# Six heads' weight folding moved behind the batch loop, early loads and split normalisation at the stage borders, unused TensorE products in three pauses

## What was changed

- Heads are folded 4, 2, 2 and 2 in the four turns of the batch loop, and six behind it, between the last shared FFN's products. The stores of zeros and the loads of the first expert weights move to earlier heads.
- The raw expert weights have three buffers instead of two, so a whole expert is loaded in the first stage.
- In the combine each tile of 128 rows is added, normalised and transposed by itself; before, the four tiles went through each step together.
- The loads of wqc, wvo and kvs for the attention are issued by SP (wqc already in the combine), where ACT issued them as the attention began.
- The last FFN's batch 0 is normalised and transposed within the attention's last batch, as the attention does for its own coming batches, and the first weight group is loaded within the attention into xT of batches 1 and 2, which are no longer read, and one further buffer. The transposes of batch 1 in the last FFN come one unit later.
- PE runs products that nothing reads: 3 of 128x512 fp32 zeros before the first loads are in, 12 transposes of the identity ahead of the second expert tile, and 8 transposes before each tile's wait in the combine.

The diff, cut to its core (similar re-indexing by `hs` and `b0` elsewhere is left out):

```diff
@@ -250,6 +251,9 @@
     MIX = 1
+
+    HEADS = [range(0, 4), range(4, 6), range(6, 8), range(8, 10), range(10, H)]
+    STEP = [b for b, hs in enumerate(HEADS) for _ in hs]
...
@@ -434,10 +438,14 @@
                     load_x(b + 1, s_x)
-                if h >= 6 and h < 6 + E:
-                    store_zeros(h - 6)
-                if h in (12, 13):
-                    expert_load(sp, e_raw, s_eraw, d["w13_e"], d["w2_e"], h - 12)
+                if 4 <= h < 8:
+                    store_zeros(2 * (h - 4))
+                    store_zeros(2 * (h - 4) + 1)
+                if h == 8:
+                    expert_load(sp, e_raw, s_eraw, d["w13_e"], d["w2_e"], 0)
+                if h == 9:
+                    expert_load(sp, e_raw, s_eraw, d["w13_e"], d["w2_e"], 1)
+                    expert_load(sp, e_raw, s_eraw, d["w13_e"], d["w2_e"], 2)
                 if h + 1 < H:
...
@@ -455,10 +463,10 @@
+            nc.gpsimd.memset(zeros[:, :], 0.0).then_inc(s_id, 1)
             nc.gpsimd.memset(keep.ident[:, :], 0.0)
             nc.gpsimd.memset(ones1[:, :], 1.0)
-            nc.gpsimd.memset(zeros[:, :], 0.0).then_inc(s_zero, 1)
             for j in range(8):
...
@@ -642,14 +652,16 @@
                 hidden(f, 2)
-                wc_out(h + 2)
+                wc_out(hs[len(hs) // 2])
                 silu(f, 4)
                 hidden(f, 3)
-                prepared(h + 2)
-                wc_out(h + 3)
+                prepared(hs[len(hs) // 2])
+                if len(hs) == 4:
+                    wc_out(hs[3])
                 silu(f, 5)
                 hidden(f, 4)
-                prepared(h + 3)
+                if len(hs) == 4:
+                    prepared(hs[3])
                 hidden(f, 5)
...
@@ -668,9 +680,17 @@
                 hidden(f, p - 2)
+                if p == 4:
+                    wc_out(HEADS[B][0])
+                    prepared(HEADS[B][0])
                 silu(f, p)
+            wc_out(HEADS[B][1])
             hidden(f, 4)
             hidden(f, 5)
+            prepared(HEADS[B][1])
+            for h in HEADS[B][2:]:
+                wc_out(h)
+                prepared(h)
...
@@ -1021,9 +1043,15 @@
                 hidden_low(f, p - 1)
+                if p == 4:
+                    folded_low(HEADS[B][0])
             hidden_low(f, 5)
+            folded_low(HEADS[B][1])
             for t in range(NT):
                 take(f, t)
+                if t > 0:
+                    folded_low(HEADS[B][1 + t])
+            folded_low(HEADS[B][5])
...
@@ -1045,9 +1073,13 @@
                 upto(pe, s_plo, h)
-                upto(pe, s_s8, h // 4)
-                if h % 4 < 2:
-                    upto(pe, s_lo, 4 * (h // 4))
+                b = STEP[h]
+                if b < B:
+                    upto(pe, s_s8, b)
+                else:
+                    pe.wait_ge(s_place, 1)
+                if h < HEADS[b].start + 2:
+                    upto(pe, s_lo, 4 * b)
                 for t in range(Q3):
...
@@ -1152,27 +1184,32 @@
+            pe.wait_ge(s_id, 1)
+            for n in range(3):
+                nc.tensor.matmul(psG[:, :], zeros[:, 0:P], zeros[:, :], start=True, stop=True)
             pe.wait_ge(s_w0, 32)
-            pe.wait_ge(s_id, 1)
+            pe.wait_ge(s_id, 2)
             for w in range(2):
             for b in range(B):
-                f, h, more = b - 1, 4 * b, b + 1 < B
+                f, hs, more = b - 1, HEADS[b], b + 1 < B
                 scores(f)
                 gate(f, 0)
-                folded(h)
+                folded(hs[0])
                 up(f, 0)
-                folded_query(h)
+                folded_query(hs[0])
                 if more:
                 gate(f, 2)
-                folded(h + 1)
+                if len(hs) == 4:
+                    folded(hs[1])
                 up(f, 2)
-                folded_query(h + 1)
+                if len(hs) == 4:
+                    folded_query(hs[1])
                 if more:
...
@@ -1181,14 +1218,16 @@
                 up(f, 3)
-                folded(h + 2)
+                folded(hs[-2] if len(hs) == 4 else hs[1])
                 bad_sum(b)
                 gate(f, 4)
-                folded_query(h + 2)
+                folded_query(hs[-2] if len(hs) == 4 else hs[1])
                 up(f, 4)
-                folded(h + 3)
+                if len(hs) == 4:
+                    folded(hs[3])
                 gate(f, 5)
-                folded_query(h + 3)
+                if len(hs) == 4:
+                    folded_query(hs[3])
                 up(f, 5)
...
@@ -1209,20 +1248,31 @@
             pe.wait_ge(s_hot, 1)
-            pe.wait_ge(s_plo, H)
             chosen = both[:, :, :].rearrange("p t e -> p (t e)")
                 gate(f, p)
+                if p == 3:
+                    folded(HEADS[B][0])
+                if p == 5:
+                    folded(HEADS[B][1])
                 up(f, p)
+                if p == 3:
+                    folded_query(HEADS[B][0])
+                if p == 5:
+                    folded_query(HEADS[B][1])
             for t in range(NT):
                 down(f, t)
+                if t > 0:
+                    folded_query(HEADS[B][1 + t])
+                folded(HEADS[B][2 + t])
+            folded_query(HEADS[B][5])
 def expert_raw(sc):
-    return ([sc.sb(f"e_raw{i}", [P, KD * HE]) for i in range(2)],
-            [sc.sem(f"e_raw_loaded{i}") for i in range(2)])
+    return ([sc.sb(f"e_raw{i}", [P, KD * HE]) for i in range(3)],
+            [sc.sem(f"e_raw_loaded{i}") for i in range(3)])
...
@@ -1234,7 +1284,7 @@
     src = w13[m, e, :, :, :] if m < 2 else w2[e, :, :, :]
-    sp.dma_start(raw[n % 2][:, :].rearrange("p (k n) -> p k n", k=expert_piece(m)[0]), src).then_inc(s_raw[n % 2], 16)
+    sp.dma_start(raw[n % 3][:, :].rearrange("p (k n) -> p k n", k=expert_piece(m)[0]), src).then_inc(s_raw[n % 3], 16)
...
@@ -1295,8 +1345,8 @@
             load(1, 1)
-            for n in range(2, 5):
-                sp.wait_ge(s_wlo, n - 1)
+            for n in range(3, 6):
+                sp.wait_ge(s_wlo, n - 2)
                 expert_load(sp, raw, s_raw, w13, w2, n)
...
@@ -1461,6 +1509,8 @@
             incoming(0, 0, 0)
+            for n in range(12):
+                nc.tensor.transpose(psD[0][:, 0:P], keep.ident[:, :], keep.ident[:, :])
...
@@ -1555,8 +1606,6 @@
             def _(sp):
-                if first is None:
-                    ffn_load_group(sp, raw, s_raw, w13, w2, 0, NJ)
                 with sp.Fori(1, NG) as g:
...
@@ -1571,23 +1620,24 @@
             def split_hi(a, g, par, m):
-                a.wait_ge(s_raw[m], 16 * g + 16)
-                nc.scalar.activation(split_dst(par, m)[:, 0, :], raw[m][:, :], ACT.Copy, scale=SC).then_inc(s_whi, 1)
+                if isinstance(g, int) and g == 0:
+                    a.wait_ge(s_early[m], 16)
+                else:
+                    a.wait_ge(s_raw[m], 16 * g)
+                src = early[m] if isinstance(g, int) and g == 0 else raw[m][:, :]
+                nc.scalar.activation(split_dst(par, m)[:, 0, :], src, ACT.Copy, scale=SC).then_inc(s_whi, 1)
                 v.wait_ge(s_whi, 3 * g + m + 1)
-                nc.vector.scalar_tensor_tensor(split_dst(par, m)[:, 1, :], raw[m][:, :], SC, split_dst(par, m)[:, 0, :],
+                src = early[m] if isinstance(g, int) and g == 0 else raw[m][:, :]
+                nc.vector.scalar_tensor_tensor(split_dst(par, m)[:, 1, :], src, SC, split_dst(par, m)[:, 0, :],
                                                ALU.mult, ALU.subtract).then_inc(s_wlo, 1)
             def _(a):
-                if norm:
-                    ln.root(nc, a, 0, 0)
                 for m in range(3):
                     split_hi(a, 0, 0, m)
-                if norm:
-                    ln.highs(nc, a, 0)
-                    ln.root(nc, a, 1, 1)
+                ln.root(nc, a, 1, 0)
...
@@ -1623,15 +1673,10 @@
             def _(v):
-                if norm:
-                    ln.stats(nc, v, 0)
-                    ln.rows(nc, v, 0)
                 for m in range(3):
                     split_lo(v, 0, 0, m)
-                if norm:
-                    ln.lows(nc, v, 0)
-                    ln.stats(nc, v, 1)
-                    ln.rows(nc, v, 1)
+                ln.stats(nc, v, 1)
+                ln.rows(nc, v, 1)
...
@@ -1688,12 +1733,12 @@
                         pe.wait_ge(s_wlo, 3 * g + 2)
-                    if norm and isinstance(g, int) and g == 0:
-                        pe.wait_ge(ln.s_lo, 4 * b + 4)
+                    if norm and isinstance(g, int) and g == 0 and b > 0:
+                        pe.wait_ge(ln.s_lo, 4 * b)
                     for j in range(NJ):
                         q = (b * NJ + j) % 2
-                        if norm and isinstance(n, int) and n == 2:
+                        if norm and isinstance(n, int) and n == 3:
                             ln.transposes(nc, pe, 1)
...
@@ -1777,6 +1822,7 @@
```

(144 more changed lines are left out.)

87 lines of the change are left out of this document (46 added, 41 removed).

## What the kernel has to compute

```python
x = x + xattn0(ctx_512, layernorm(x), Wq, Wk, gamma_raw)  # graph: (1-g)*ln(x) + g*(A + A^T)/2, A = sigmoid(sim) where sim is in the top 30% of its row
x = x + ffn0(layernorm(x), gate_w, w1, w2, w3, sw1, sw2, sw3)  # shared SwiGLU FFN (704) + 2 of 8 experts (352) for each row
x = x + xattn1(layernorm(x), ctx_512, Wq, w_kc_q, w_kc_kv, W_qr, W_kr, Wo)  # 16 heads, latent attention, 64-wide scores
x = x + ffn1(layernorm(x), w_gate, w_up, w_down)  # SwiGLU FFN, 2048 hidden
```

## Where the time went without the edit

| | |
|---|---|
| median of 3 runs | 1862.2 us (1860.63 to 1864.72) |
| profiled execution | 1868.14 us, span 1866.4 us |
| PE busy | 1685.9 us (90%), 10260 instructions |
| DVE busy | 1075.2 us (58%) |
| ACT busy | 697.6 us (37%) |
| POOL busy | 477.6 us (26%) |
| moved by DMA | 132.61 MB, mean 71 GB/s |

### Its profile

One profiled execution on the slowest core, in us unless ns is written; L12 is line 12 of the kernel. 1 busy time (PEld: TensorE's weight loads), 2 busy tenths in 40 slices (PEclk: granted clock), 3 DMA queues, 4 the chain that ended last, 5 costly groups with the idle time before them and its releaser, 6 DMA issues. The chain is left out here.

```text
span 1866.4 us, 28904 instructions
## 1 busy us (share of the span) xinstructions
PE 1685.9 (90%) x10260; PEld 837.4 (45%) x10261; DVE 1075.2 (58%) x2338; ACT 697.6 (37%) x1412; POOL 477.6 (26%) x538
## 2 busy tenths in 40 slices
PE   5599999499999547999999999999799999999999
PEld 2344444166566313444444444444344444444444
DVE  6888885122222247778888887777574333334332
ACT  5334433122222226666666666666331111111000
POOL 3010111577777414234223322222000000000000
PEclk7599999799999868999999999999999999999999
DMA  6353550545545450001000000000211000000001
GB/s 197 100 171 108 173 186 29 197 164 184 170 159 179 147 180 24 1 12 32 4 1 24 24 1 1 1 1 1 84 53 36 33 15 32 23 1 1 1 34 57
DMA packets 68426, 132.61 MB, mean 71 GB/s; under 512 B 15184, under 2 KB 25808, under 8 KB 66768
## 3 DMA queue, kind: packets, MB, share of 16 engines
q1 hardware_dynamic: 52976, 80.12, 12.9%
q0 software_dynamic: 11616, 43.52, 7.1%
q10 hardware_dynamic: 3712, 7.34, 1.1%
HBM read 88.75 MB, written 42.21 MB: 70 GB/s over the span
## 5 line engine op out<-in xcount | busy, mean ns | idle before, releaser
L1903 POOL TENSOR_SCALAR p<-p,rinv 128x512 f32<-128x512 f32 x256 | 184.7, 734 | 435.5 <-DVE rinv L2116 435.5
L2046 ACT ACTIVATE p<-psS,nmx 128x512 f32<-128x512 f32 x256 | 173.8, 683 | 137.2 <-DVE nmx L2120 137.1
L2125 DVE TENSOR_TENSOR pT<-psT,pT 128x512 f16<-128x512 f32 x256 | 174.7, 683 | 49.4 <-ACT pT L2039 49.3
L1606 ACT ACTIVATE f_silu<-f_psG 128x512 f32<-128x512 f32 x64 | 38.2, 597 | 398.1 <-PE f_psU L155 398.0
L1655 DVE SCALAR_TENSOR_TENSOR f_silu<-f_psU,f_silu 128x512 f32<-128x512 f32 x64 | 44.3, 691 | 218.2 <-ACT f_silu L1606 218.2
L2039 ACT ACTIVATE pT<-psT 128x512 f16<-128x512 f32 x256 | 138.9, 594 | 82.4 <-PE psT L1946 80.0
L2120 DVE TENSOR_REDUCE nmx<-psS 128x1 f32<-128x512 f32 x256 | 163.7, 681 | 3.9 <-PE psS L1932 1.9
L1919 PE MATMUL psQK<-xT_later,wqc 128*128 128x512 f16 x384 | 97.9, 393 | 14.6 <-DVE K L2101 14.6
L1932 PE MATMUL psS<-K,Q 64*128 64x512 f16 x768 | 106.4, 383 | 1.0 <-ACT p L2046 1.0
L1946 PE MATMUL psT<-ident,p 64*128 64x64 f32 x2048 | 91.9, 230 | 16.0 <-DVE pT L2125 16.0
L153 PE MATMUL f_psG<-xT_later,f_w 128*128 128x512 f16 x256 | 98.0, 383 | 9.0 <-DVE xT_later L133 9.0
(11 more groups left out here) (314 smaller groups left out, 3584.1 us busy)
## 6 DMA issues: line engine op xcount, KB each, us to landing
e_raw<-in_w_e POOLq DMA_DIRECT2D x19, 768.0 KB, 4.6
f_raw<-in_w SPq DMA_DIRECT2D x12, 1024.0 KB, 4.8
expert_inputs<-zeros SPq DMA_DIRECT2D x8, 1280.0 KB, 6.0
e_x<-expert_inputs SPq DMA_DIRECT2D x39, 256.0 KB, 3.0
expert_outputs<-e_y SPq DMA_DIRECT2D x39, 256.0 KB, 2.0
x<-in_x SPq DMA_DIRECT2D x4, 1024.0 KB, 7.1
r_wo<-in_woT SPq DMA_DIRECT2D x16, 256.0 KB, 3.2
r_wq<-in_wq SPq DMA_DIRECT2D x16, 256.0 KB, 3.0
```

The source lines that it names most:

```text
L1903: nc.gpsimd.tensor_scalar(p32[n % 2][h][:, :], p32[n % 2][h][:, :], rinv[:, n % 2, h:h + 1], 1.0, ALU.mult, ALU.mult).then_inc(s_norm, 1)
L2046: nc.scalar.activation(p32[i][h][:, :], psS[h][:, :], ACT.Exp, bias=nmx[:, i, h:h + 1], accum_out=rsum[:, i, h:h + 1]).then_inc(s_exp, 1)
L2125: nc.vector.tensor_tensor(half_of(n, part, 1), turned_half(part), half_of(n, part, 0), ALU.subtract).then_inc(s_tlo, 1)
```

## Forecast, written ahead of the run

TensorE was taken to bound the kernel nearly everywhere but stand still around stage borders. Terms of 14 + 12 + 3 + 6 + 1 = 36 us took 1862.2 to 1826 us, range 1810 to 1842.

## Measured

Run time stayed within half a per cent, down by 0.34%.

The changed kernel takes 1858.95 us (median of 20 runs, 1853.96 to 1863.65) against 1864.51 us before (20 runs, 1860.63 to 1872.0). The ratio is 0.9966, with a 95% interval of 0.9957 to 0.9974: 5.6 us faster by the medians, where 36 us were forecast. The profiled execution after took 1854.09 us (span 1852.4), the one before 1868.14 (span 1866.4).

What follows compares the result with a forecast made beforehand.

Steps and rivals of the forecast that it cites:

- the move of six heads' folding behind the batch loop: Before the experts: six heads, 16 us of TensorE products, leave the batch loop and fill the 20.9 us scatter wait; 14 us gained.
- some back: Behind the batch loop: last head's evacuation and store, and heads' weights loaded beside the scatter, reduce the gain; no separate size.
- Starved loads: Behind the batch loop: six heads' loads beside scatter and expert weights starve folding, ending TensorE and scatter late; no chance given.
- that warning: Strongest way to a slower time: starved folding, and VectorE keeping the batch loop from shortening; about 1872 us, no chance given.
- ScalarE's own transfer issues at the attention's start: Attention's start: ScalarE spends 12.8 us issuing and TensorE waits 13.8 us for the key; issuing on SyncE gains 12 us.
- The combine by single tiles: Combine after the experts: normalising tile by tile gains perhaps 3 us, against four serial chains on VectorE.
- the four chains: Combine: four serial chains on VectorE, named as counting against the 3 us gain; no separate size.
- The last FFN's early weights and norm: Before the last FFN: waits of 5.2 and 9.0 us go, weights' split stays, transposes move into attention; net 6 us gained.
- The unread products: In TensorE's pauses: they raise the clock for a few us at most; 1 us gained in all.
- a little: Before the experts: the third preloaded weight piece helps slightly, within the 14 us; no separate size.

## Review

### Why the prediction was wrong

**The direction was right, the size was not: 36 us were forecast and 5.6 us measured (1864.5 to 1859.0 us).** The main cause is the move of six heads' folding behind the batch loop. It was counted as a gain of 14 us and is a loss of 12: with the six heads put back into the loop, and with them the stores of zeros and the first expert weights' loads at their old heads, the kernel took 1847.0 us. With the six heads left out altogether, and those stores and loads where the change has them, it took 1841.0, so it is the heads that cost.

**Where that step failed, first half: the loop did not get shorter by the heads' TensorE time.** I took 16 us of products out and let the loop shrink by about as much, because TensorE is over 90% busy there. The 16 us were misread to begin with: the rows of the 140 us stretch hold eight heads and not nine (16, 64 and 48 products at 2, 8 and 6 for a head), so 24.7 us are 3.1 us a head and 18.5 for six. Against the kernel with the heads put back the last batch's router scores begin only 5.6 us earlier (293.1 for 298.7 us). The loop also holds the graph's chain through VectorE (count, mask, rows) that comes back to TensorE several times in a batch. The heads' products had filled TensorE's time while that chain ran; when they left, two of its waits grew from 1.4 to 7.3 us and from nothing to 6.3 us, while others shrank, so TensorE waited 5.7 us more in all. Its busy time fell by only 11 us (195.5 to 184.5), in part because other products ran slower: the granted clock over the loop was 0.93 for 0.95, and from 200 to 220 us it was 0.84, where it was 1.00 with the heads in the loop. That the longer waits lower the clock isn't shown, as it stayed at 1.00 there when the six heads were left out altogether, and the loop was then 3.2 us shorter. In the loop the six heads cost the stage 8.8 us, not their full products.

**Second half: behind the loop the heads end last.** I saw a wait of 20.9 us before the experts and poured 16 us of products into it. But the products do not fall into the wait: they stand between the shared FFN's products, which before were done at 346 us, some 12 us before the last scatter was issued. With the heads the products end 15.6 us after the last scatter issue (366.3 and 350.7), and then the last head's evacuation, split, store and its landing need 6.3 us more until the experts' first load at 372.7. TensorE was busy for 64.2 us of 79.6 between the scores and the experts' first load, before for 44.0 of 62.9: the six heads take 20 us there, 3.4 us each and not 2.7. The 15.4 us left idle are in their chain: 9.1 us of waits before their products, 4.0 of it for their loads, and the 6.3 us behind the last. Without the heads the experts' first load is issued at 352.8, with them in the loop at 361.6. I gave "some back" for the last head's evacuation and store but put no price on it, and never wrote down the time at which the last head would end beside the time at which the scatter would.

**Starved loads were the strongest way to a slower time, and they are not the reason.** With the loads of five of the six heads left out, TensorE's waits for them went, waits of 2.39 us for the evacuation of the head before came in their place, and the experts' first load was issued only 0.5 us earlier. A head's turn remained 10.3 us. That kernel took 1852.4 us, 6.5 us less than the changed one; the stage gives about 1 us of it, and where the rest lies is open. The other half of that warning, that VectorE keeps the loop from getting shorter, did come true in part: it is the first half above.

**ScalarE's own transfer issues at the attention's start: right.** 12 us were forecast. The first product with wqc came 15.3 us after the attention's first product before and 2.9 us after, and with the issues given back to ScalarE the kernel took 1870.3 us, 11.3 us more. This one part carries most of what the change gives. The six kvs issues took 12.8 us on ScalarE and 9.45 us on SyncE, so most of their time stays; on SyncE they merely hold up no evacuation. The key's evacuation began 13.1 us after its last product's start behind these issues (675.97 and 662.91), and 0.66 us after it without them. The Trainium skill says in "Perfetto Trace Analysis", section "What "DMA-bound" means", that an issuing engine's track that is solid with DMA slices shows descriptor generation and not data movement. The trace has such a solid stretch of 12.8 us on ScalarE; what the engine did in it, it doesn't show, and the DMA engines were moving 386 GB/s in the ten us from 670 us on.

**The combine by single tiles: wrong sign, small.** A gain of 3 us was forecast; from the last expert output to the attention's first product it is 31.0 us instead of 28.5. Sum, statistics, root, reciprocal, scaling and the low half of the tile before make a chain of 3.7 to 4.3 us on VectorE for each tile, while the first tile's rows are in 9.2 us after the stage's first issue and the others follow faster than VectorE takes them (with the tiles taken together the sums began 2.2 us apart, each after a short wait for its rows). From the first sum to the last low half it is 18.5 us, where the four tiles taken together needed 16.5. The prediction named the four chains and then did not add them up. It isn't shown that taking the tiles together would win in the changed kernel: tried with the unread products left between the transposes, it was 33.5 us.

**The last FFN's early weights and norm: right in size.** A net 6 us was forecast. The gap from the attention's last product to the first gate product went from 18.3 to 7.9 us. The attention before it became 0.9 us longer, measured from its first product with wqc, and the FFN's body 3.5 us longer (512.7 for 509.2 us): 2.2 us of it is a new wait of the second batch's transposes for their normalised rows, which VectorE makes behind the weights' split. What is left is 6.0 us. This part was read from the two traces and not undone by itself.

**The unread products: as small as forecast.** 1 us was forecast, and without them the kernel took 1859.4 us against 1859.0, with intervals of the ratio that overlap. In the first pause they move the first batch's scores ahead by 2.8 us, of which 1.7 us are left when the last batch's scores begin. The two single traces are 5.2 us apart at the first expert output (397.3 with them, 402.5 without), so a gain of a few us isn't excluded, but the timed runs don't show one.

So the large terms are +12 us for the moved heads and -11.3 us for the issues, both undone in a kernel of their own and timed. The measured -5.6 us then leaves -6.3 us to the other parts together. The traces have -6.0 for the last FFN, +2.5 for the combine, -2.7 in the first batch and -3.5 from the experts' first load to their first output (28.1 to 24.6 us). In that last stretch a wait of 7.3 us for the first rows' low halves shrank to 0.5; the prediction had put only "a little" on it, inside the 14 us, for the weights loaded ahead. Together these are -9.7 us, 3.4 more than is left. That is within what the experts' part varied by, 235.0 to 243.1 us over eight profiles, so the account closes only to some 3 us. The two profiles are 14.0 us apart: the experts' part was 3.2 us shorter in the one after, the one before was 3.6 us above its kernel's median, and the one after 4.9 us below.

### What to carry to other kernels

A wait at the end of a stage is filled for nothing only by work that ends, with its evacuation and store, before the thing waited for; put the two end times side by side before counting the wait as free. Work taken out of a busy loop shortens it only as far as no other chain sets its length: ask which waits that work was hiding. An engine with evacuations to do should not issue a run of transfers ahead of them; an engine with nothing to evacuate issues them nearly as slowly (9.45 for 12.8 us here), at no cost.

### What the runs showed of the hardware

The time to issue a transfer varied fivefold here: on ScalarE the first two (wqc and wvo) took 0.40 and 0.56 us, the six kvs loads behind them 12.83 us together. On SyncE the six took 9.45 us behind wvo, which took 0.36. In both kernels the DMA engines were busy meanwhile (a share of 1.02 to 1.03 at 383 to 386 GB/s in the ten us from 670 us on). Whether it is the large transfers ahead on the queue or the busy DMA engines that slow the issues, no run here separates. I had not expected that one issue could hold its engine for 2.1 us (12.83 / 6).

TensorE's granted clock fell to 0.50, which is 1.2 GHz, in the pauses. In the changed kernel's profile the unread transposes did not lift it in the combine: from 655 to 670 us it was still 0.50. But with the six heads put back, and the same transposes, it read 1.00 from 650 to 658 us, and 0.50 again from 661 to 664 as the attention began; so the same code finds either level, and in both profiles the clock was at 0.50 when the attention began. The first 12 products of the attention with wqc took 5.30 us before, 5.13 in the changed kernel, 4.34 with the heads put back, and 4.92 with the unread products left out. In the first pause the unread products did change the pace: the eight products that follow took 3.80 us with them and 5.88 without.
